# Block numbers of a turn of the edge loop: three packed words on VectorE instead of ten register loads

**Profile.** One profiled execution on the slowest core, in us unless ns is written; L12 is line 12 of the kernel. 1 busy time (PEld: TensorE's weight loads), 2 busy tenths in 40 slices (PEclk: granted clock), 3 DMA queues, 4 the chain that ended last, 5 costly groups with the idle time before them and its releaser, 6 DMA issues.

```text
span 1553.0 us, 31063 instructions
## 1 busy us (share of the span) xinstructions
PE 1373.7 (88%) x8562; PEld 1127.0 (73%) x8563; DVE 1154.0 (74%) x3493; ACT 873.3 (56%) x1694; POOL 867.4 (56%) x876
## 2 busy tenths in 40 slices
PE   4555999998799999999999999999998857999991
PEld 2455665555589989999989999998996644777771
DVE  7999536662489899999899999989983576444442
ACT  1342223441277777777777777777773343655560
POOL 2388770003177777777777777777740014666651
PEclk7765899998899999999999999999999968999996
DMA  7400110002133333333333333333891072444437
GB/s 193 100 4 4 39 51 22 1 1 69 37 103 105 96 92 104 101 94 100 100 95 96 105 96 95 104 98 92 91 151 75 1 280 57 69 68 67 67 58 261
DMA packets 71088, 133.78 MB, mean 86 GB/s; under 512 B 23059, under 2 KB 43699, under 8 KB 70526
## 3 DMA queue, kind: packets, MB, share of 16 engines
q0 software_dynamic: 36560, 77.33, 22.3%
q1 hardware_dynamic: 33692, 52.51, 10.8%
q10 hardware_dynamic: 780, 3.24, 0.5%
HBM read 107.70 MB, written 25.29 MB: 86 GB/s over the span
## 4 chain that ended last, share of the span: by engine, by line
PE 46%; DVE 28%; issue 16%; ACT 5%; DMA 3%; DVEq 2%; ACTq 0%; POOL 0%; POOLq 0%; SPq 0%
PE ps L1069 7%; DVE est L1580 6%; PE ps L737 6%; PE ps L869 5%; DVE msg_t L1585 4%; PE ps L833 3%; DVE place_val_t L1434 3%; ACT msg1T_hi_t L1197 2%; PE ps L971 2%; PE ps L949 2%; PE ps L945 2%; PE ps L944 2%; DVE lane_hot_e_t L1429 2%; PE ps L1098 2%; PE ps L1097 2%
## 5 line engine op out<-in xcount | busy, mean ns | idle before, releaser
L660 POOL DMA_INDIRECT msg_t<-dst_table,stage_idx x448 | 440.2, 983 | 128.9 <-issue 128.3
L944 PE MATMUL ps<-w_hi_t,msg1T_hi_t 128*128 128x256 f32 x896 | 252.5, 303 | 0.0
L1204 ACT ACTIVATE msg1n_t<-msg_t,nw_b,nw_y 128x256 f32<-128x256 f32 x448 | 242.3, 590 | 0.0
L1216 ACT ACTIVATE msg_t<-msg_t 128x512 f32<-128x512 f32 x224 | 141.6, 632 | 178.5 <-DVE msg_t L1585 175.7
L945 PE MATMUL ps<-w_lo_t,msg1T_hi_t 128*128 128x256 f32 x896 | 234.1, 283 | 0.0
L971 PE MATMUL ps<-msg_t,hot_t 128*125 128x256 f32 x896 | 231.7, 380 | 0.0
L629 POOL DMA_INDIRECT sorted_edges<-sort_sb_t,chunk_to x112 | 136.4, 1218 | 85.2 <-DVE chunk_to L1421 51.6
L949 PE MATMUL ps<-w_hi_t,msg1T_lo_t 128*128 128x256 f32 x896 | 182.0, 285 | 1.0 <-DVE msg1T_lo_t L1573 0.4
L647 POOL TENSOR_TENSOR nw_y<-nw_v,minus_half 128x4 f32<-128x4 f32 x112 | 116.5, 1040 | 104.5 <-DVE nw_v L1549 97.2
L945 PEld LDWEIGHTS ps<-w_lo_t,msg1T_hi_t 128*128 128x128 f32 x896 | 171.9, 192 | 0.0
L944 PEld LDWEIGHTS ps<-w_hi_t,msg1T_hi_t 128*128 128x128 f32 x896 | 170.3, 190 | 0.0
(11 more groups left out here) (329 smaller groups left out, 2858.9 us busy)
## 6 DMA issues: line engine op xcount, KB each, us to landing
near_rows<-row_list SPq DMA_DIRECT2D x44, 320.0 KB
w_sb_t<-in_L_ffn_W_dram SPq DMA_DIRECT2D x16, 512.0 KB, 8.7
msg_t<-dst_table,stage_idx POOLq DMA_INDIRECT x448, 2.7
res_t<-in_x_dram SPq DMA_DIRECT2D x1, 3125.0 KB
total<-zero_chunks_t SPq DMA_DIRECT2D x1, 3125.0 KB, 39.1
dst_table<-dst_stage SPq DMA_DIRECT2D x25, 125.0 KB
xm_table<-xm_t POOLq DMA_DIRECT2D x5, 625.0 KB, 7.7
sum_a_t<-total SPq DMA_DIRECT2D x5, 625.0 KB, 10.7
```

The lines of the kernel that those rows point to most:

```text
L660: pool.indirect_dma_start(out=msg1[:, k, j, :], out_offset=None, in_=dst_table, in_offset=bass.IndirectOffsetOnAxis(stage_idx[:, G * k + j ...
L944: pe.matmul(o[j], part(msg1T_hi, j, c), w2_hi[:, c, :], start=(c == 0), stop=False)
L1204: m = A(msg1n[:, (kl + 1) % 2, j, :], msg1[:, kk, j, :], ACT.Identity, bias=nw_b[:, kk, j:j + 1], scale=nw_y[:, kk, j:j + 1])
L1216: A(v, v, ACT.Silu).then_inc(msg1_sb, 1)
```

**Timings so far.**

| what | before |
|---|---|
| median of three runs | 1550.47 us (1550.32 to 1551.03) |
| the profiled execution | 1554.71 us, its span 1553.0 us |
| TensorE matmul busy | 1373.7 us, 88% of the span |
| VectorE busy | 1154.0 us, 74% |
| ScalarE busy | 873.3 us, 56% |
| GpSimd busy | 867.4 us, 56% |
| aggregate add, L1565 | 224 times, 92.2 us busy, 49.9 us idle before it, 44.3 us of that "issue" |

**Task.**

```python
def _L0_gnn_ref(h, e, d2, mW1, mb1, ln_g, ln_b, mW2, mb2, uW1, ub1, uW2, ub2):
    ei, ej = (e[0], e[1])
    x = jnp.concatenate((h[ei], h[ej], d2), axis=-1)
    msg = jax.nn.silu(x @ mW1 + mb1)
    msg = _layer_norm(msg, ln_g, ln_b)
    msg = jax.nn.silu(msg @ mW2 + mb2)
    agg = jax.ops.segment_sum(msg, ei, num_segments=h.shape[0])
    y = jnp.concatenate((h, agg), axis=-1)
    return h + jax.nn.silu(y @ uW1 + ub1) @ uW2 + ub2

xn = _layernorm(x, axis=-1)
x = x + gnn(xn, stack([src, dst]), edge_weight1, ...) + mix(xn, ...)
x = x + ffn(_layernorm(x), ...)        # eight experts, the best two of each token
```

**Change tried.** Ahead of the loop VectorE spreads the block numbers into rows of ten for each turn and puts four, three and three of them together in three integer words, six bits each. In the loop it loads the three words of the turn into registers and takes the ten numbers out of them by shifts and masks. TensorE goes on loading its numbers from `unit_blk`.

```diff
+        TURNS = -(-(UNITS + 9) // TURN) + 1
+        unit_f = at("unit_f_t", [1, TURNS, TURN], F32, "work", 19456)
+        word_f = at("word_f_t", [1, TURNS, 3], F32, "edges", 6144)
+        words = at("words_t", [1, TURNS, 3], I32, "edges", 6464)
...
+        def unpack_blocks(engine, blk, i):
+
+            packed = registers(engine, words[:].rearrange("a t w -> a (t w)"), 3 * i, 3, NB * 64 ** 3)
+            for w, (first, count) in enumerate(((0, 4), (4, 3), (7, 3))):
+                for q in range(count):
+                    blk[first + q] = nc.s_assert_within(
+                        (packed[w] >> 6 * q) & 63 if q else packed[w] & 63, 0, NB - 1,
+                        skip_runtime_bounds_check_because="each word is put together of block numbers below its largest")
...
+            step(dve.memset(unit_f[:], 0.0))
+            step(dve.tensor_copy(unit_f[:].rearrange("a t q -> a (t q)")[:, 9:9 + UNITS], unit_blk[:]))
+            at_unit = lambda q: unit_f[:, :, q]
+            for w, (first, count) in enumerate(((0, 4), (4, 3), (7, 3))):
+                step(dve.scalar_tensor_tensor(word_f[:, :, w], at_unit(first + count - 1), 64.0, at_unit(first + count - 2),
+                                              ALU.mult, ALU.add))
+                for q in range(first + count - 3, first - 1, -1):
+                    step(dve.scalar_tensor_tensor(word_f[:, :, w], word_f[:, :, w], 64.0, at_unit(q), ALU.mult, ALU.add))
+            step(dve.tensor_copy(words[:], word_f[:]))
             dve.wait_ge(upd_w_in, 48)
             step(dve.tensor_tensor(bias_bc[:], bias_bc[:], bout_bc[:], ALU.add))
...
-            def edge_step(n, k, turn_near, turn_rows):
+            def edge_step(n, k, turn, turn_near, turn_rows):
...
                 if k == 0:
-                    load_blocks(mybir.EngineType.DVE, blk, n - 9, 0, TURN)
+                    unpack_blocks(mybir.EngineType.DVE, blk, turn)
```

More of the change, by code:

```diff
@@ L309, in gps_layer @@
         nw_t = s("nw_t", [128, 2, G])
+        TURNS = -(-(UNITS + 9) // TURN) + 1
+        unit_f = at("unit_f_t", [1, TURNS, TURN], F32, "work", 19456)
+        word_f = at("word_f_t", [1, TURNS, 3], F32, "edges", 6144)
+        words = at("words_t", [1, TURNS, 3], I32, "edges", 6464)
+        assert TURNS * TURN * 4 <= 1024 and TURNS * 12 <= 320
         place["w2c_raw"], size_of["w2c_raw"], filled["w2c_raw"] = place["weights"] + 4096, 2048, 0
@@ L1606, in _ @@
             for n in range(-1, FROM * TURN):
-                edge_step(n, n % TURN, near_of(n), 32 * (n // TURN) + 32)
+                edge_step(n, n % TURN, n // TURN, near_of(n), 32 * (n // TURN) + 32)
             with dve.Fori(FROM, UNITS // TURN - 1) as i:
@@ L1612, in _ @@
                 for k in range(TURN):
-                    edge_step(TURN * i + k, k, 16 * i + near_of(k), 32 * i + 32)
+                    edge_step(TURN * i + k, k, i, 16 * i + near_of(k), 32 * i + 32)
             st.leave(UNITS // TURN - 1 - FROM)
```

**Forecast.** VectorE was taken to bound the edge loop, its only wait the hole at each turn's start. 1.2 us less a turn over 22 turns gave 26 us, about 23 us after TensorE's share: 1527 us, between 1518 and 1540.

**After the run.** The kernel now needs 1.4% less time.

The changed kernel takes 1528.64 us, the median of six runs (1525.74 to 1532.26), against 1550.58 us of the kernel before (1549.05 to 1555.89). The ratio is 0.9856, 95% interval 0.9835 to 0.9876: 1.4% faster, 21.9 us. The profiled execution took 1526.59 us, its span is 1524.8 us. The time at which the edge loop starts differs by up to 5 us between the profiled executions of these kernels, one for each (VectorE's first instruction of it stands between 408.87 and 414.13 us). Of the 28.1 us between the profiled executions of the kernel before and of the changed one, 4.2 us are this start (413.39 - 409.19), so the loop itself is compared by its own stretches.

A forecast was written before the change was run, and what follows sets the result against it.

The forecast's parts named there:

- The hole: VectorE's idle time before a turn's first aggregate add, about 2.1 us; forecast to fall to about 0.9 us.
- the unpacking: Ten masks and seven shifts per turn on VectorE, forecast to cost 0.2 to 0.6 us, 0.97 us if none fuse.
- The rival: Edge loop: 40 separate register instructions cost 2.3 us, the hole grows 0.7 us, about 1566 us; chance of slower 0.06.
- The co-limit: TensorE in the edge loop: weight loads wait only 1.2 us a turn, so it takes back some 10% of the gain.
- The packing: A dozen tiny operations ahead of the loop, about 2.5 us, falling into VectorE's 4.76 us wait for ScalarE.

**Why the prediction was right.**

The forecast was 1527 us in 1518 to 1540, and 1528.64 us was measured; 23 us were to be gained, 21.9 were.

**What bounds the loop.** The forecast said that VectorE sets the pace of the edge loop, and that the ten-register load ahead of the first add of a turn is the only time it loses. This was right. With the load at ten registers, at six that never begin at a multiple of 16 bytes, and at three, the turn was 33.47, 32.72 and 32.13 us, with holes of 2.10, 1.34 and 0.68 us: from ten to six, 0.76 us less hole gave 0.75 us less turn, one for one. The main cause of the gain is the smaller load: with three registers and neither packing nor unpacking the kernel took 1525.65 us and a turn the same 32.13 us, against 1550.58 us and 33.47 us before.

**The hole.** The forecast priced three registers at 0.69 us in proportion and the unpacking at 0.2 to 0.6 us, for a hole of 0.9 us, 1.2 us less a turn and 26 us in 22 turns. The load measured 0.75 us, but nearly all of the unpacking is outside the hole: each number is worked out at its use, one or two operations of 45 ns and a fused one a step, and in nine steps of ten ahead of the engine. So the hole is 0.68 us, 1.42 less. The mis-sized term is the unpacking: 0.2 to 0.6 us were forecast, and with three registers and no unpacking the hole was 0.60 us, so it is about 0.08 us of the hole and nothing of the turn. The rival, in which 40 separate register instructions make the hole larger than before and the kernel takes 1566 us, falls with it.

**The co-limit.** The forecast let TensorE take back some 10%, since its weight loads waited only 1.2 us a turn. TensorE is the pace now: the chain from 600 to 900 us is its products alone, one unit in 3.21 us, and it never waits from 500 to 1000 us. Of the 1.42 us less hole a turn shows 1.34 us ((568.96 - 546.15) / 17), so TensorE takes back 0.08 us, 6%. With VectorE's load taken out altogether the turn stayed at 32.14 us, so the remaining 0.68 us hole is worth nothing in the steady turns. With TensorE's loads taken out as well, it was again 32.14 us: what is left as the floor is the products themselves. No run shortened the products, so this last step rests on the chain and on the missing waits.

**What the sum left out.** Up to the last turns, in some 20 turns, the loop gained 26.7 us, more than the 23 us that the forecast left of its 26 us for 22 turns. Over the whole loop of the profiled execution it gained 23.6 us: in the last turns VectorE waited 4.0 us for gathered rows, where the kernel before never did. The forecast did not have this term. That it had the total nearly right is in part luck: it put the gain of a turn too low (23 / 22 = 1.05 us against 1.34 us), and this made room for the loss at the end. The gathers are slow there in the kernel before too, 8.5 us from issue to landing at the median against 2.7 us earlier in the loop, so the change does not make them slow. That the quicker loop now runs into them fits this, but was not tested, and what slows them is open; VectorE's waits for them vary from 0.3 to 4.0 us among the variants.

**The packing.** It was forecast at 2.5 us behind a wait of VectorE for ScalarE. It took 2.4 us and the wait shrank from 4.76 to 2.27 us, so it cost nothing.

**What to carry to other kernels.**

A load of registers from a table can leave its engine idle for nearly as long as it takes: here VectorE's ten registers took 2.29 us and left a hole of 2.10 us. Count it in us per register (0.23 here) and look for it in the idle time that ends in "issue", since no busy figure shows it. It need not cost anything on an engine with work queued: TensorE's three loads a turn, 1.90 or 2.55 us together, cost the steady turns nothing, as the turn was the same without them.

Before pricing the gain, look for the engine next to the pace: its waits per turn tell about how much can be won (here 1.2 us of waits, and 1.34 us won), and the rest of the hole is then free in the steady turns. Expressions of loaded registers were worked out at their use here and passed behind queued work but for about 0.08 us, whereas of VectorE's ten-register load only some 0.2 us did.

**What the runs showed of the hardware that was not expected.**

The time of a register load of four words or more depended here on where its first word lies. Six words on VectorE took 0.82 us from an address at a multiple of 16 bytes and 1.41 us from four bytes further, in all 18 loads of each kind from 480 to 1075 us; the kernel lost 12.0 us by it. Three words took 747 to 773 ns in all 18 loads, also in the turns in which they began at such a multiple. TensorE's load of four block numbers in the kernel before shows the same: it starts at word 10 x turn, at a multiple of 16 bytes in every second turn, and takes 337 ns in one turn and 1007 ns in the next. Two loads of that line, 33.5 us apart:

```profile
L442 PEldq TENSOR_LOAD <-unit_blk x1: 337/337/337, 539.3 to 539.3; - x1
```

```profile
L442 PEldq TENSOR_LOAD <-unit_blk x1: 1007/1007/1007, 572.8 to 572.8; - x1
```

The ten-word load began at word 10 x turn - 9, never at such a place, and took 2.29 to 2.31 us in every turn from 480 to 1075 us. The difference of 590 to 670 ns fits a first group of four words that comes at once when it is aligned, the words after it singly: four aligned words took 337 ns, and two more at 0.23 us each make 0.80 us, near the 0.82 us measured. This is an estimate from these runs and not shown by itself; whether later groups gain too, and what ten aligned words take, was not tried. The Trainium skill (Runtime: NRT & Kernel Launch, "Instruction fetch mechanics") gives about 200 ns a register for loads from HBM, even in bulk. The unaligned loads here, from on-chip memory, agree roughly (2.29 us for ten, 229 ns each), the aligned ones do not (0.82 us for six, 137 ns each).
